# Two transformer layers on one core: 64-column norm products, a halved quantised layer, and a delta loop of four turns

**Trace summary.** The page is one execution under the profiler, slowest core; times in us unless marked ns, Lnnn a source line. Parts: engine busy times, 40 slices in busy tenths (PEclk is TensorE's granted clock), DMA queues, the critical chain, the costliest instruction groups (busy, mean ns, idle before and its releaser), DMA issues. The chain is left out here.

```text
span 1944.8 us, 29203 instructions
## 1 busy us (share of the span) xinstructions
PE 1785.4 (92%) x9780; PEld 1244.6 (64%) x9780; DVE 1257.4 (65%) x3261; ACT 994.2 (51%) x2293; POOL 132.6 (7%) x125
## 2 busy tenths in 40 slices
PE   6899999999999999999999765899999999999897
PEld 4577677667766766776676553555555566776654
DVE  5787788788878778877877658322223644454535
ACT  5676677677767667776766431211111344444411
POOL 1001001100101010010101000100000000000000
PEclk8998899999989889988988887899999999999999
DMA  2101110110111011111101100123322100000010
GB/s 89 33 15 27 38 21 25 34 39 17 30 33 40 12 29 40 18 27 35 39 6 23 23 33 0 56 66 94 94 84 70 30 25 28 14 22 5 20 41 30
DMA packets 135860, 68.19 MB, mean 35 GB/s; under 512 B 109744, under 2 KB 118448, under 8 KB 135472
## 3 DMA queue, kind: packets, MB, share of 16 engines
q1 hardware_dynamic: 135728, 66.45, 13.4%
HBM read 59.01 MB, written 7.41 MB: 34 GB/s over the span
## 5 line engine op out<-in xcount | busy, mean ns | idle before, releaser
L451 PE MATMUL ps<-xT,w_in 128*128 128x512 f32 x512 | 233.0, 604 | 13.3 <-DMA w_in<-in_w_in 7.1
L1485 PE MATMUL ps<-xT,m_w 128*128 128x512 f32 x400 | 180.0, 592 | 1.1 <-PEq L109 1.1
L451 PEld LDWEIGHTS ps<-xT,w_in 128*128 128x128 f32 x512 | 95.5, 193 | 119.2 <-issue 112.4
L1001 DVE SCALAR_TENSOR_TENSOR conv<-raw,conv_cur,conv 128x1020 f32<-128x1020 f32 (+2 forms) x96 | 122.3, 1275 | 43.8 <-ACT conv L759 41.5
L1522 ACT ACTIVATE m_sg<-ps 128x512 f32<-128x512 f32 x50 | 29.9, 597 | 219.3 <-PE ps L1485 219.3
L1565 DVE TENSOR_TENSOR m_mid<-ps,m_weight 128x512 f32<-128x512 f32 x44 | 30.4, 691 | 165.8 <-PE ps L1485 165.8
L1485 PEld LDWEIGHTS ps<-xT,m_w 128*128 128x128 f32 x400 | 75.8, 190 | 75.6 <-issue 73.1
L478 PE MATMUL ps<-w_z,xT 128*128 128x256 f32 x512 | 123.6, 379 | 0.0
L1001 DVE SCALAR_TENSOR_TENSOR vT<-raw,conv_cur,vT 128x1020 f32<-128x1020 f32 (+2 forms) x96 | 122.0, 1271 | 1.7
L638 PE MATMUL ps<-w_out,E 128*128 128x256 f32 x512 | 116.3, 381 | 0.0
L1038 DVE SCALAR_TENSOR_TENSOR Bm<-ps,c_neg,E 128x128 f32<-128x128 f32 x256 | 77.4, 343 | 51.9 <-PE ps L525 45.2
(11 more groups left out here) (295 smaller groups left out, 3847.5 us busy)
## 6 DMA issues: line engine op xcount, KB each, us to landing
m_w<-in_m_w SPq DMA_DIRECT2D x25, 384.0 KB, 3.3
w_in<-in_w_in SPq DMA_DIRECT2D x16, 512.0 KB, 4.0
m_weight<-m_comb_rows SPq DMA_DIRECT2D x20, 256.0 KB, 4.5
x_w<-in_x_w SPq DMA_DIRECT2D x8, 640.0 KB, 3.8
w_z<-in_w_in SPq DMA_DIRECT2D x16, 256.0 KB, 3.1
w_out<-in_w_out SPq DMA_DIRECT2D x16, 256.0 KB, 3.0
d_blocks_out<-blk_uu SPq DMA_DIRECT2D x16, 256.0 KB, 2.2
f_raw<-in_f_w SPq DMA_DIRECT2D x8, 384.0 KB, 3.2
```

The source lines that it names most:

```text
L451: done = pe.matmul(ps[:, 2 * (ct % 2) + h, :], w_in[:, c, ct * P:(ct + 1) * P], k.xT[:, c, h * 512:(h + 1) * 512], start=c == 0, stop=c == ...
L1001: ins = dve.scalar_tensor_tensor(to, src, conv_cur[:, w:w + 1], to, ALU.mult, ALU.add)
L1485: done = pe.matmul(ps[:, 4 + 2 * half + m, :], w_gu[q][:, m, c, :], k.xT[:, c, half * HALF:(half + 1) * HALF], start=c == 0, stop=c == KT - 1)
```

**Starting point.**

- median of 3 runs: 1955.32 us (1932.37 to 1958.21)
- profiled execution, its own time: 1946.61 us
- its span: 1944.8 us
- mean granted TensorE clock: 0.946
- PE busy: 1785.4 us (92%)
- DVE busy: 1257.4 us (65%)
- ACT busy: 994.2 us (51%)

**Computes.**

```python
def _smooth_quant_linear(x, w):
    amax_x = jnp.max(jnp.abs(x), axis=0)
    amax_w = jnp.max(jnp.abs(w), axis=0)
    s = jnp.sqrt(jnp.maximum(amax_x, EPS) / jnp.maximum(amax_w, EPS))
    s = jnp.maximum(s, EPS)
    xs = x / s
    ws = w * s
    x_scale = jnp.maximum(jnp.max(jnp.abs(xs), axis=-1, keepdims=True), EPS) / QMAX
    w_scale = jnp.maximum(jnp.max(jnp.abs(ws), axis=-1, keepdims=True), EPS) / QMAX
    x_q = jnp.clip(jnp.round(xs / x_scale), -QMAX, QMAX)
    w_q = jnp.clip(jnp.round(ws / w_scale), -QMAX, QMAX)
    return x_q @ w_q.T * x_scale * w_scale.T

def _expert_forward(xe, guw, dw):
    h = _smooth_quant_linear(xe, guw)
    gate, up = jnp.split(h, 2, axis=-1)
    a = jax.nn.silu(gate) * up
    return _smooth_quant_linear(a, dw)
```

**Modification.** In the delta layer each norm product has 64 columns instead of 2: 32 neighbours on each side of the constants' boundary, of which VectorE reads one each. The loop covers four turns and the last four turns are written out. In the quantised layer the steps go by halves of the rows. ScalarE scales and shifts the weights; the rounding is done on the turned tensors, in which the scales lie along partitions, and they are then turned back, so the diagonals are gone. The one row of scales that must lie along the free axis goes through DRAM. The weight's maxima are taken in the layer norm ahead. VectorE adds the last four tiles to the residual.

```diff
@@ -25,6 +25,8 @@
 STEPS_OF_TURN = 4 * (TAPS - 2) + 13 + 2 + 1
 LN_EPS, RMS_EPS, L2_EPS = 1e-5, 1e-6, 1e-6
 KEEP_BUSY = 4
+AHEAD = 4
+SS_OF_TILE = 64
 KEEP_FIRST = (4 * P, 2 * P)
 PROJECT_AT = (1, 2, 4)
 
@@ -100,7 +102,7 @@
         return self.const[:, at:at + n]
 
 
-def layer_norm(k, load=None, clear=()):
+def layer_norm(k, load=None, clear=(), then=None):
 
 
     nc, ln, n = k.nc, k.ln, k.norms
@@ -129,6 +131,8 @@
             for t in range(NT):
                 dve.tensor_scalar(k.x_res[:, t, :], k.x_res[:, t, :], mv[:, t, 0:1], rstd[:, t:t + 1],
                                   ALU.subtract, ALU.mult).then_inc(ln["normed"], 1)
+            if then is not None:
+                then(dve)
 
         @block.gpsimd
         def _(pool):
@@ -341,11 +345,11 @@
         def turns(engine, first, turn):
 
             first()
-            with engine.Fori(0, TURNS // 2 - 1) as it:
-                for q in range(2):
-                    turn(it * 2 + q, q, True)
-            turn(TURNS - 2, 0, True)
-            turn(TURNS - 1, 1, False)
+            with engine.Fori(0, TURNS // AHEAD - 1) as it:
+                for n in range(AHEAD):
+                    turn(it * AHEAD + n, n % 2, True)
+            for n in range(TURNS - AHEAD, TURNS):
+                turn(n, n % 2, n < TURNS - 1)
 
         @block.sync
         def _(sp):
@@ -458,9 +462,10 @@
                 pe.wait_ge(sq_added, t + 1)
                 pe.wait_ge(raw_done, t * 4 + 3)
                 assert C_LT == C_UT + P
-                middle = k.const[:, C_UT + P // 2 - 1:C_LT + P // 2:P]
+                middle = k.const[:, C_UT + P // 2 - SS_OF_TILE // 2:C_UT + P // 2 - SS_OF_TILE // 2 + 2 * P]\
+                    .rearrange("p (w n) -> p w n", w=2)[:, :, 0:SS_OF_TILE // 2]
                 for tile in range(NT):
-                    done = pe.matmul(ps[:, 0, 2 * tile:2 * tile + 2], sq[:, tile, :], middle, start=True, stop=True)
+                    done = pe.matmul(ps[:, 0, SS_OF_TILE * tile:SS_OF_TILE * (tile + 1)], sq[:, tile, :], middle, start=True, stop=True)
                 done.then_inc(ss_ready, 1)
 
             def project_z(t, *tiles, peeled=False):
@@ -1012,7 +1017,8 @@
 
                 dve.wait_ge(cur_ready, t + 1)
                 dve.wait_ge(ss_ready, t + 1)
-                dve.tensor_scalar(ss[:].rearrange("p t w -> p (t w)"), ps[:, 0, 0:2 * NT], L2_EPS, None, ALU.add)\
+                dve.tensor_scalar(ss[:].rearrange("p t w -> p (t w)"), ps[:, 0, SS_OF_TILE // 2 - 1:NT * SS_OF_TILE:SS_OF_TILE // 2],
+                                  L2_EPS, None, ALU.add)\
                     .then_inc(sse_ready, 1)
                 dve.wait_ge(sse_ready, t + 1)
                 dve.tensor_scalar(eps_q[q][:], ss[:, :, 1], RMS_EPS * P, None, ALU.mult)
@@ -1239,13 +1245,13 @@
             coefficients(0, 0)
             taps(0, 3)
             invert_blocks(0)
-            with dve.Fori(0, TURNS // 2 - 1) as it:
-                steps.loop(it, 2 * STEPS_OF_TURN)
-                for q in range(2):
-                    turn(it * 2 + q, q, True)
-            steps.end(TURNS // 2 - 1)
-            turn(TURNS - 2, 0, True)
-            turn(TURNS - 1, 1, False)
+            with dve.Fori(0, TURNS // AHEAD - 1) as it:
+                steps.loop(it, AHEAD * STEPS_OF_TURN)
+                for n in range(AHEAD):
+                    turn(it * AHEAD + n, n % 2, True)
+            steps.end(TURNS // AHEAD - 1)
+            for n in range(TURNS - AHEAD, TURNS):
+                turn(n, n % 2, n < TURNS - 1)
 
 
 def quant_layer(k):
@@ quant_layer @@
+    TAIL, HT, HB = 4, NT // 2, B // 2
...
+        def weight_maxima(dve):
+            dve.wait_ge(w_loaded, 16)
+            dve.tensor_reduce(amax[:, 1, 0:KT * B], wT[:].rearrange("p c b s -> p (c b) s"), AX.X, ALU.max, apply_absolute_value=True)
+            dve.memset(shift[:, 0:1], ROUND)
+            dve.memset(shift[:, 1:2], -ROUND)
+
+        layer_norm(k, load_first, clear=k.delta_sems, then=weight_maxima)
...
+        @block.sync
+        def _(sp):
+            for lin in range(2):
+                sp.wait_ge(sc_ready, lin + 1)
+                sp.dma_start(scales_dram[lin], sc[:, lin, :]).then_inc(row_stored, 16)
+                sp.wait_ge(row_stored, 16 * lin + 16)
+                sp.dma_start(rows[lin][:], scales_dram[lin].rearrange("p t -> (p t)").partition_broadcast(P)).then_inc(row_loaded, 16)
...
-                dve.tensor_tensor(slabs(vs[:])[:, 0:n, :], V[lin], col(rs, 0), ALU.mult).then_inc(scaled, 1)
-                dve.tensor_tensor(slabs(ws[:])[:, 0:n, :], W[lin], col(s, 0), ALU.mult).then_inc(scaled, 1)
-
-                for q in range(2):
-                    dve.wait_ge(turned, 2 * lin + q + 1)
-                    rows = ps[:, 4 * q:4 * q + 2 * kt, :].rearrange("p a (t n) -> p (a t) n", n=kt * P)
-                    ins = dve.tensor_reduce(top[:, q, :], rows, AX.X, ALU.max, apply_absolute_value=True)
+                factor = rs[:, 0, 0:n].rearrange("p (c b) -> p c b", b=B)
+                for h in range(2):
+                    own_b = slice(h * HB, (h + 1) * HB)
+                    dve.tensor_tensor(vs[:, 0:kt, own_b, :], V[lin][:, :, own_b, :],
+                                      factor[:, :, own_b].unsqueeze(3).to_broadcast([P, kt, HB, S]), ALU.mult).then_inc(v_scaled, 1)
+
+                for q, sem in enumerate((v_turned, w_turned)):
+                    for h in range(2):
+                        dve.wait_ge(sem, 2 * lin + h + 1)
+                        ins = dve.tensor_reduce(top[:, q, h * HT:(h + 1) * HT], by_row(half_of(q, h, kt), kt), AX.X, ALU.max,
+                                                apply_absolute_value=True)
                 steps.done(dve, ins)
-                steps.done(dve, dve.tensor_scalar(sc[:], top[:], EPS, 1.0 / QMAX, ALU.max, ALU.mult))
-                steps.done(dve, dve.reciprocal(rsc[:], sc[:]))
-                for q in range(2):
-                    dve.tensor_tensor(diag[:, q, :, :], k.c(C_ID).unsqueeze(1).to_broadcast([P, NT, P]),
-                                      rsc[:, q, :].unsqueeze(2).to_broadcast([P, NT, P]), ALU.mult).then_inc(diag_ready, 1)
-                dve.tensor_tensor(diag_sc[:], k.c(C_ID).unsqueeze(1).to_broadcast([P, NT, P]),
-                                  sc[:, lin, :].unsqueeze(2).to_broadcast([P, NT, P]), ALU.mult).then_inc(diag_ready, 1)
-
-                for q, (src, dst) in enumerate(((vs, vq), (ws, wq))):
-                    dve.wait_ge(rows_ready, 3 * lin + q + 1)
-                    r = ps[:, 4 * q:4 * q + 2, :].rearrange("p a n -> p (a n)")
-                    flat = lambda ap: ap[:, 0:kt, :, :].rearrange("p c b s -> p c (b s)")
-                    steps.done(dve, dve.tensor_tensor(flat(src), flat(src), r.unsqueeze(1).to_broadcast([P, kt, B * S]), ALU.mult))
-                    steps.done(dve, dve.tensor_scalar(flat(src), flat(src), ROUND, ROUND + QMAX, ALU.add, ALU.min))
-                    dve.tensor_scalar(flat(dst), flat(src), ROUND - QMAX, ROUND, ALU.max, ALU.subtract).then_inc(quantised, 1)
+                dve.tensor_scalar(sc[:], top[:], EPS, 1.0 / QMAX, ALU.max, ALU.mult).then_inc(sc_ready, 1)
+                dve.wait_ge(sc_ready, lin + 1)
+                dve.reciprocal(rsc[:], sc[:]).then_inc(rsc_ready, 1)
+                dve.wait_ge(rsc_ready, lin + 1)
+
+                def limit_w(h):
+                    dve.wait_ge(w_shifted, 2 * lin + h + 1)
+                    dve.tensor_scalar(own_half(wr, h, kt), own_half(wr, h, kt), ROUND + QMAX, ROUND - QMAX, ALU.min, ALU.max)\
+                        .then_inc(w_limited, 1)
+
+                def quantise_v(h):
+                    dve.wait_ge(v_back, 2 * lin + h + 1)
+                    dve.tensor_scalar(vq[:, 0:kt, h * HB:(h + 1) * HB, :].rearrange("p c b s -> p c (b s)"),
+                                      by_chunk(half_of(0, h, kt), kt), ROUND - QMAX, ROUND, ALU.max, ALU.subtract)\
+                        .then_inc(v_quantised, 1)
+
+                for h in range(2):
+                    steps.done(dve, dve.tensor_tensor(by_row(own_half(vr, h, kt), kt), by_row(half_of(0, h, kt), kt),
+                                                      rsc[:, 0, h * HT:(h + 1) * HT].unsqueeze(2).to_broadcast([P, HT, kt * P]),
+                                                      ALU.mult))
+                    dve.tensor_scalar(own_half(vr, h, kt), own_half(vr, h, kt), ROUND, ROUND + QMAX, ALU.add, ALU.min)\
+                        .then_inc(v_limited, 1)
+                limit_w(0)
+                quantise_v(0)
+                limit_w(1)
+                quantise_v(1)
...
+                    dve.wait_ge(mixed, NT)
+                    own_t = slice(NT - TAIL, NT)
+                    dve.tensor_tensor(k.x_res[:, own_t, :], k.x_res[:, own_t, :], mix[:, own_t, :], ALU.add)
...
-                for i, (bank, d) in enumerate(((0, diag[:, 0, :, :]), (4, diag[:, 1, :, :]), (6, diag_sc[:]))):
```

(182 more changed lines are left out.)

**Forecast.** The prediction took TensorE and its falling clock to bound the delta layer, and a VectorE chain the quantised layer. Its sum was 1955 - 28 (falls) - 16 (quantised layer) - 3 (loop) = 1908 us, range 1870 to 1942.

**Effect.** Faster: a run takes 2.8% less time than it did.

| | before | after |
|---|---|---|
| median | 1956.76 us (4 runs, 1932.37 to 1961.0) | 1888.79 us (4 runs, 1888.37 to 1895.22) |
| ratio, 95% interval | | 0.9717 [0.9667, 0.9766] |
| span of the profiled execution | 1944.8 us | 1886.6 us |
| mean granted TensorE clock | 0.946 | 0.976 |
| delta layer's last output product starts | 1148.2 us | 1106.5 us |

The two profiled executions are 58.2 us apart. Of these 1148.2 - 1106.5 = 41.7 us come in the delta layer and 75.5 - 59.3 = 16.2 us behind it, up to the next layer norm's first product; what follows takes 721.1 and 720.8 us.

What follows compares the result with a forecast made beforehand.

Steps and rivals of the forecast that it cites:

- the falls are priced at 4.3 us each, 43 us in all: Delta layer: some ten of fifteen turns show TensorE's clock falling, about 10 x 4.3 = 43 us hanging on it.
- the clock falls in the norm products: Delta layer: in the slow turn read, TensorE's clock falls to 1.2 GHz in the two-column norm products, 3.96 us more.
- the wider products cost nothing: Delta layer: 64-column norm products, as many and held by weight loads at about 0.12 us a record, take no longer.
- two thirds of the falls would go, 28 us: Delta layer: wider norm products change TensorE's work where the clock falls, removing two thirds of the falls, 28 us saved.
- halving the quantised layer saves 16 us: Quantised layer, a chain on VectorE: halves let TensorE and ScalarE work beside it; 9, 5 and 2 us, together 16.
- The six full-width passes between scales and products: Quantised layer, 14.2 us from the scales to the products: three diagonals and six full-width passes were to go.
- the longer loop saves 3 us: Delta layer's loop: two back edges of six remain; with waits of about 1 us at the turns' starts, 3 us saved.
- its start of 1955 us: Whole kernel: the time before the change from which the forecast subtracted its savings, 1955 us.

**Why the prediction was right, and where terms were off.**

The main cause is the clock in the delta layer. TensorE sets the pace there, and in ten of fifteen turns its granted clock fell from 2.4 to 1.2 GHz around the two-column norm products. With the norm products at 64 columns alone, and nothing else changed, the kernel took 1906.3 us against 1948.88 beside it (0.9811 [0.9771, 0.985]), no turn fell, and the delta layer ended 42.4 us earlier in the trace. The whole change ended it 41.7 us earlier. What it is in this stretch that lets the clock fall in some turns and not in others stays open.

- **That the falls are priced at 4.3 us each, 43 us in all: right.** The delta layer's 42.4 us over ten falls are 4.2 each. With the norm products at two columns and everything else of the change kept, the kernel took 1930.7 us; in its trace fourteen of fifteen turns fell and the delta layer ended 58.1 us later, 4.15 for each. The price was read from one turn and holds as a mean: from the norm products to the solve the ten turns took 9.6 to 11.5 us instead of 7.2. That the clock falls in the norm products was true of five of them; in the other five it fell just behind.
- **That the wider products cost nothing: right.** Sixteen records took 2.00 us instead of 1.95, and their weight loads start 0.11 us apart at both widths.
- **That two thirds of the falls would go, 28 us: the term that was mis-sized.** All ten went, so it was 42 us. I had no row to say how many would go: five turns kept their clock through the same work, and I took that for a reason to expect only a part. One product of 512 columns that nobody reads, put ahead of the two-column norm products, also took the falls from ten turns to two, so the norm products need not themselves be wide: other work of TensorE in this stretch does it too. That variant took 1932.26 us, since the added product held TensorE for 0.96 us in each turn. The first of the decay sums, 512 columns, takes 0.38 us at the higher clock and 0.59 to 0.61 at the lower. The Trainium skill ("TensorE: Matmul & The Clock Gate", Part 1) describes a gate with these two levels that follows how busy TensorE has been; the granted clocks of 1.00 and 0.50 agree with the two levels.
- **That halving the quantised layer saves 16 us: right, in its parts too.** With that layer alone changed its stretch took 57.7 us instead of 74.0. In the trace of the whole change, from the layer norm's first product to the end of the first gating 47.4 us became 37.0 (10.3 saved, 9 estimated), the second product up to its last scaling went from 23.5 to 19.2 (4.3, 5 estimated), the closing addition and the step to the next layer norm from 3.2 to 1.6 (1.6, 2 estimated). The six full-width passes between scales and products did not all go: VectorE still makes four, in halves, and ScalarE two; the stretch went from 14.2 to 8.8 us. The row of scales that goes through DRAM has a price, but it is the copy's: in the second product VectorE waits 3.67 us for ScalarE's copy of that row, 1.2 of them after the products have ended, and ScalarE goes from the rounding to that copy without a wait for the load.
- **That the longer loop saves 3 us: wrong.** With the loop of two turns put back in the changed kernel, 1890.01 us stood beside 1891.51. The wait at the back edges (the jumps from the loop's end to its start) was there and did go, 5.8 to 2.6 us, but TensorE then waited 3.5 us more for VectorE's part of the triangular inversions and for the loads behind it. The step that failed was to take a wait's length for its price. The Trainium skill ("Runtime: NRT & Kernel Launch", Instruction fetch mechanics) says that a taken branch whose target has not been fetched ahead stalls the engine's instructions, which would favour the longer loop; the traces show waits of up to 1.7 us at these edges and no gain in the time from having fewer.

The sum missed by 1908 - 1889 = 19 us. Of these the falls are 14, and about 6 lie in its start of 1955 us, the median of three runs: 18 and 11 further runs of the kernel before had medians of 1948.88 and 1949.94. The loop's 3 us go the other way, and 2 are left over. The two parts alone multiply to 0.9811 x 0.9887 = 0.970, the whole change measured 0.9717 [0.9667, 0.9766] and, a second time, 0.9693 [0.966, 0.9725]: nothing is left over for the loop, though 3 us, 0.15%, would not show within these intervals.

**What to carry to other kernels.**

Where TensorE sets the pace, read its clock turn by turn: where a repeated row of matmuls takes 7 us in some turns and 11 in others, and the granted clock is lower in the long ones, the difference is the price of the fall. Here wider products, whose weight loads set their pace, held the clock for 0.05 us a turn, while a product added for the purpose cost 0.96. A wait that stands at a loop's edge is worth its length only if no other engine is behind as well: here 3.2 us fewer at the edges came with 3.5 us more later in the turns. Look at the next wait in the turn first.

**What the runs showed of the hardware that was not expected.**

- The kernel before scatters, and the change removes most of that: 1932.37 to 1961.72 us in 33 runs of before, 1886.98 to 1895.22 in ten runs of the changed kernel. In 18 of the runs of before the mean granted clock was 0.952 in the fastest run and 0.938 in the slowest. In the profiled executions ten turns of fifteen fell in the kernel before, eleven with only the quantised layer changed and fourteen with two-column products in the changed kernel, so the count is not fixed by the norm products' form alone. The Trainium skill ("TensorE: Matmul & The Clock Gate", Part 1) calls the count of slow matmuls at a kernel's start "run-variable"; here the clock of one kernel's runs varies too, by falls far behind the start.
- With the wider products one turn still fell in each of two profiled executions of the changed kernel. Both times the clock fell ahead of the norm products, behind a wait of TensorE on VectorE's transposes of 1.78 and 1.77 us; waits of 1.72 and 2.10 us at the same place in other turns had no fall behind them, so the wait's length alone does not decide. With the loop put back to two turns the longest wait there was 1.1 us and no turn of the loop fell.
